# Second phase of a four-phase kernel: two row tiles per turn, the small products and the vector pieces dealt to new places

**Profiler page.** How to read it: one execution, slowest core, us unless ns; L and a number is a source line. 1 busy time by engine, 2 the same in 40 slices (tenths; PEclk the granted TensorE clock), 3 DMA queues, 4 the chain that set the end, 5 groups by cost and what they waited for, 6 DMA issues and landing times. The chain is left out here.

```text
span 2362.3 us, 50381 instructions
## 1 busy us (share of the span) xinstructions
PE 2058.8 (87%) x16753; PEld 1050.3 (44%) x16753; DVE 1772.4 (75%) x3160; ACT 1489.6 (63%) x3202; POOL 1147.8 (49%) x1244
## 2 busy tenths in 40 slices
PE   6999978999999999999999999947888888888865
PEld 3666642344434444344443444423444444444343
DVE  6788755787887878878788787768888887888444
ACT  5777634766666666666666666623776776777631
POOL 4455413676445764457644576012454554554400
PEclk9999987999999999999999999966999999999977
DMA  2000000000000000000000000011212121212065
GB/s 81 2 2 2 2 16 0 1 1 0 0 0 0 0 0 0 0 0 0 0 0 0 0 0 1 1 27 55 62 51 60 49 60 49 62 52 58 4 224 178
DMA packets 69610, 65.03 MB, mean 28 GB/s; under 512 B 9153, under 2 KB 59938, under 8 KB 69410
## 3 DMA queue, kind: packets, MB, share of 16 engines
q1 hardware_dynamic: 68498, 61.70, 8.7%
q10 hardware_dynamic: 912, 0.79, 0.1%
HBM read 44.90 MB, written 17.56 MB: 26 GB/s over the span
## 5 line engine op out<-in xcount | busy, mean ns | idle before, releaser
L775 ACT ACTIVATE b_probT<-banks 128x512 f32<-128x512 f32 x512 | 305.9, 598 | 320.9 <-PE banks L864 320.5
L728 POOL TENSOR_TENSOR b_vprod<-b_xvg,b_wv 128x2560 f32<-128x2560 f32 x62 | 277.8, 4480 | 451.2 <-DVE b_wv L983 448.7
L1704 DVE TENSOR_REDUCE c_nmax<-banks 128x2 f32<-128x1024 f32 (+3 forms) x512 | 402.7, 817 | 96.2 <-PE banks L1578 92.3
L954 DVE TENSOR_REDUCE b_nmax<-banks 128x2 f32<-128x1024 f32 x256 | 312.3, 1220 | 194.1 <-PE banks L854 188.9
L764 ACT ACTIVATE b_prob<-banks,b_nmax 128x512 f32<-128x512 f32 x512 | 352.2, 688 | 20.0 <-DVE b_nmax L954 18.7
L1392 POOL TENSOR_SCALAR_AFFINE_SELECT c_ex<-c_ex 128x256 f32<-128x256 f32 x512 | 201.8, 406 | 318.7 <-ACT c_ex L1466 215.1
L864 PEld LDWEIGHTS banks<-ident,b_prob 128*128 128x128 f32 x2048 | 228.9, 141 | 261.8 <-issue 186.5
L1466 ACT ACTIVATE c_ex<-banks 128x512 f32<-128x512 f32 x512 | 277.6, 595 | 96.7 <-PE banks L1593 93.6
L864 PE MATMUL banks<-ident,b_prob 128*128 128x128 f32 x2048 | 312.5, 280 | 6.7 <-ACT b_prob L764 0.4
L875 PE MATMUL banks<-b_probT,b_v 128*64 128x512 f32 x1024 | 275.5, 616 | 29.2 <-issue 19.8
L854 PE MATMUL banks<-b_k,b_q 64*128 64x512 f32 x1024 | 293.9, 652 | 2.9 <-ACT b_prob L764 2.2
(11 more groups left out here) (259 smaller groups left out, 3577.9 us busy)
## 6 DMA issues: line engine op xcount, KB each, us to landing
d_w<-in_L_ffn_w SPq DMA_DIRECT2D x16, 1024.0 KB, 15.3
c_stack<-c_parts SPq DMA_DIRECT2D x186, 64.0 KB, 2.0
c_k<-c_stack SPq DMA_DIRECT2D x124, 96.0 KB
c_q<-c_stack SPq DMA_DIRECT2D x64, 96.0 KB
x<-in_L_attn_x SPq DMA_DIRECT2D x16, 256.0 KB, 2.8
out<-x SPq DMA_DIRECT2D x16, 256.0 KB, 3.7
d_b<-in_L_ffn_w SPq DMA_DIRECT2D x8, 256.0 KB
c_q<-c_shifts SPq DMA_DIRECT2D x64, 12.0 KB
```

The costliest lines, as they stand in the source:

```text
L728: own.only(nc.gpsimd.tensor_tensor(vprod[:, :, :, :], xvg[:, i, 0:VC].rearrange("p (a e k) -> p a e k", a=1, e=E).to_broadcast([P, H, E, DH]),
L775: nc.scalar.activation(probT[:, hh, i, :], PS[:, TURN + hh, :], ACT.Copy).then_inc(turned_taken, 1)
L954: nc.vector.tensor_reduce(nmax[:, pr % 2, i, :], PS[:, 2 * (i % 2):2 * (i % 2) + 2, :], AX.X, ALU.max, negate=True).then_inc(max_ready, 1)
L1704: last = nc.vector.tensor_reduce(nmax[:, hf, t, hh:hh + 2], PS[:, buf:buf + 2, c0:c0 + (t + 1) * P], AX.X, ALU.max, negate=True)
```

**Old kernel.**

| what | value |
|---|---|
| time, median of 3 runs | 2365.1 us (2362.16 to 2367.97) |
| profiled execution: time, span | 2364.02 us, 2362.3 us |
| PE busy over the whole span | 2058.8 us, 87% |
| DVE busy | 1772.4 us, 75% |
| ACT busy | 1489.6 us, 63% |
| POOL busy | 1147.8 us, 49% |
| exponentials, L764, 512 of them | 352.2 us, 688 ns each |
| copies of turned tiles, L775, 512 | 305.9 us, 598 ns each |
| row maxima, L954, 256 | 312.3 us, 1220 ns each |
| POOL's value products, L728, 62 | 277.8 us, 4480 ns each |

**Computes.**

```python
x = x + _L0_attn_ref(_layernorm(x), ...)
# the second phase: h = 8, dh = 64, e = 5, SEL = 2
x = x + _L0_ffn_ref(_layernorm(x), Wq, Wk, Ws, Wd, Wv, Wo)
...
    q = (x @ Wq).reshape(b, t, h, dh).transpose(0, 2, 1, 3)
    k = (x @ Wk).reshape(b, t, h, dh).transpose(0, 2, 1, 3)
    gl_v = (x @ Ws).reshape(b, t, h, e)
    wv = _topk_mask(gl_v, SEL) * jax.nn.sigmoid(gl_v)
    xv = jnp.einsum('btd,edk->btek', x, Wv)
    v = jnp.einsum('bthe,btek->bhtk', wv, xv)
    probs = jax.nn.softmax(jnp.einsum('bhid,bhjd->bhij', q * scale, k), axis=-1)
    attn = jnp.einsum('bhij,bhjd->bihd', probs, v)
    mask_o = _topk_mask((x @ Wd).reshape(b, t, h, e), SEL)
    out = jnp.einsum('bthe,bthk,ekd->btd', mask_o, attn, Wo)
...
x = x + _L1_attn_ref(_layernorm(x), ...)
x = x + _L1_ffn_ref(_layernorm(x), ...)
```

**Modification.**

- TensorE does two row tiles in one go: both scores first, then value product, two turns, value product, two turns, with the small products at new places between them. ScalarE and VectorE follow: the two row maxima come one after the other, and ScalarE's exponentials, copies and small copies have a new order.
- USES and PIECES are dealt anew. The statistics and the normalised rows (`stats`, `xn`), and with them POOL's power, now lie between places 1 and 4; POOL's values begin after `pick`, now at 10 instead of 9.
- POOL's value product is two instructions of 4 heads each instead of one of 8.
- `attT`, the attended tile, has two buffers; its copy waits until the small product that read the buffer last is done (`read_by`). The scores wait for the small products that they need (`taken_for`), no longer for all of the batch before.

```diff
-    USES = {0: "back2", 2: "xnT", 3: "v0", 4: "v1", 5: "v2", 6: "v3", 8: "q0", 9: "k0", 10: "back3", 12: "q1",
-            13: "k1", 14: "y0", 15: "y1", 16: "y2", 17: "out", 18: "back0", 20: "q2", 21: "k2", 26: "back1",
-            28: "q3", 29: "k3"}
-    PIECES = {0: ["prodA2"], 1: ["prodB2"], 2: ["first_sum2"], 3: ["second_sum2"], 4: ["take_v0"],
-              7: ["beats", "count1", "count2"], 8: ["take_v1", "count3", "count4"], 9: ["pick"],
-              10: ["prodA3"], 11: ["prodB3"], 12: ["first_sum3"], 13: ["second_sum3"], 14: ["stats"],
-              16: ["weights0"], 18: ["add_out", "prodA0"], 19: ["prodB0"], 20: ["second_sum0"],
-              24: ["weights1"], 26: ["prodA1"], 27: ["prodB1"], 28: ["first_sum1"], 29: ["second_sum1"],
-              30: ["weights2", "weights3", "xn"]}
+    USES = {0: "xnT", 1: "v0", 2: "back2", 4: "v1", 5: "v2", 6: "v3", 7: "q0", 9: "k1", 10: "q1", 11: "q2", 13:
+            "back3", 16: "k0", 18: "y0", 19: "y1", 20: "y2", 21: "out", 22: "back0", 24: "back1", 29: "q3", 30:
+            "k3", 31: "k2"}
+    PIECES = {1: ["stats"], 2: ["prodA2", "prodB2"], 4: ["first_sum2", "xn"], 6: ["take_v0", "beats", "count1",
+              "count2"], 8: ["count3", "count4", "take_v1"], 10: ["pick"], 11: ["second_sum2"], 13: ["prodA3",
+              "prodB3", "first_sum3"], 16: ["second_sum3"], 18: ["weights0"], 19: ["weights1"], 23: ["add_out",
+              "prodA0", "prodB0"], 25: ["second_sum0", "prodA1"], 26: ["prodB1"], 27: ["weights2"], 28:
+              ["first_sum1"], 29: ["weights3"], 31: ["second_sum1"]}
...
+    def taken_for(pr, kind, b):
+
+        if kind == "first":
+            return misc_base(kind, b)
+        last = max(ORDER.index(name) for name in ("q%d" % pr, "k%d" % pr, "out"))
+        return misc_base(kind, b) - (len(ORDER) - 1 - last)
...
-        attT = sb("attT", [P, S])
+        attT = sb("attT", [P, 2, S])
...
-                    own.only(nc.gpsimd.tensor_tensor(
-                        vprod[:, :, :, :],
-                        xvg[:, i, 0:VC].rearrange("p (a e k) -> p a e k", a=1, e=E).to_broadcast([P, H, E, DH]),
-                        wv[:, i, :].rearrange("p (h e a) -> p h e a", h=H, a=1).to_broadcast([P, H, E, DH]),
-                        ALU.mult))
+                    for h0 in (0, H // 2):
+                        heads = slice(h0, h0 + H // 2)
+                        own.ran(nc.gpsimd.tensor_tensor(
+                            vprod[:, heads],
+                            xvg[:, i, 0:VC].rearrange("p (a e k) -> p a e k", a=1, e=E).to_broadcast([P, H // 2, E, DH]),
+                            wv[:, i, :].rearrange("p (h e a) -> p h e a", h=H, a=1)[:, heads].to_broadcast([P, H // 2, E, DH]),
+                            ALU.mult))
+                    own.sync()
...
-                own = Chain(pool, pool_steps, b * (4 * T) + n_start)
+                own = Chain(pool, pool_steps, b * (5 * T) + n_start)
+                rstd_of(b + 2)
                 pool.wait_ge(gates_ready, b + 2)
-                values(own, b + 1, (0, 1))
-                rstd_of(b + 2)
-                values(own, b + 1, (2, 3))
-            own = Chain(pool, pool_steps, (B - 2) * (4 * T) + n_start)
+                values(own, b + 1, range(T))
+            own = Chain(pool, pool_steps, (B - 2) * (5 * T) + n_start)
...
-            def pair_att(g):
+            def pair_att(g, pr, turned):
+
                 act.wait_ge(in_att, g + 1)
-                nc.scalar.activation(attT[:, :], PS[:, ATT, :], ACT.Copy).then_inc(attT_ready, 1)
+                if turned is not None:
+                    act.wait_ge(in_misc, turned)
+                nc.scalar.activation(attT[:, pr % 2, :], PS[:, ATT, :], ACT.Copy).then_inc(attT_ready, 1)
...
+            def read_by(b, p, kind):
+
+                name = (None, "back2", "back3", "back0")[p]
+                if name is None:
+                    return misc_base(kind, b)
+                return None if skipped(name, kind) else number(name, kind, b) + 1
...
-                    for a in range(STEPS):
-                        i, hh = a // 2, a % 2
-                        if a == STEPS - 1 and not (kind == "first" and p == 0):
-                            pair_att(g - 1)
+                    ahead = p + 1 < PAIRS or kind != "last"
+                    place["pair"] = np_
+
+                    def move(i, hh):
                         take_turned(g, i, hh)
-                        name, n = use_at(p * STEPS + a, kind, b)
+
+                    def exp_ahead(i, hh):
+                        if ahead:
+                            exp(nb * PAIRS + np_, i, hh, not (kind == "first" and p == 0))
+
+                    def small(at):
+                        name, n = use_at(p * STEPS + at, kind, b)
                         if name:
                             run_use(name, batch_of(name, b), n)
-                        if p + 1 < PAIRS or kind != "last":
-                            place["pair"] = np_
-                            exp(nb * PAIRS + np_, i, hh, not (kind == "first" and p == 0))
+
+                    for i in range(0, T, 2):
+                        small(2 * i)
+                        small(2 * i + 1)
+                        exp_ahead(i, 0)
+                        move(i, 0)
+                        move(i, 1)
+                        small(2 * i + 2)
+                        exp_ahead(i, 1)
+                        exp_ahead(i + 1, 0)
+                        if i == T - 2 and not (kind == "first" and p == 0):
+                            pair_att(g - 1, (p - 1) % PAIRS, read_by(b, p, kind))
+                        exp_ahead(i + 1, 1)
+                        move(i + 1, 0)
+                        small(2 * i + 3)
+                        move(i + 1, 1)
...
-                        nb, np_, k_taken = b, p + 1, misc_base(kind, b)
+                        nb, np_, k_taken = b, p + 1, taken_for(p + 1, kind, b)
                     else:
                         nb, np_, k_taken = b + 1, 0, 0 if kind == "last" else number("k0", kind, b) + 1
-                    for i in range(T):
-                        if p + 1 < PAIRS or kind != "last":
-                            scores(nb * PAIRS + np_, np_, i, k_taken, True)
-                        if p:
-                            attend(b, g - 1, p - 1, i, not (kind == "first" and p == 1))
-                        elif kind != "first":
-                            attend(b - 1, g - 1, PAIRS - 1, i, True)
-                        for hh in range(2):
-                            turn(g, p, i, hh, started)
-                            name, n = use_at(p * STEPS + 2 * i + hh, kind, b)
+                    for i0 in range(0, T, 2):
+                        def small(a):
+                            name, n = use_at(p * STEPS + 2 * i0 + a, kind, b)
                             if name:
                                 run_use(name, batch_of(name, b), n)
+
+                        def meet(i):
+                            if p:
+                                attend(b, g - 1, p - 1, i, not (kind == "first" and p == 1))
+                            elif kind != "first":
+                                attend(b - 1, g - 1, PAIRS - 1, i, True)
+
+                        if p + 1 < PAIRS or kind != "last":
+                            scores(nb * PAIRS + np_, np_, i0, k_taken, True)
+                            scores(nb * PAIRS + np_, np_, i0 + 1, k_taken, True)
+                        small(0)
+                        meet(i0)
+                        small(1)
+                        turn(g, p, i0, 0, started)
+                        turn(g, p, i0, 1, started)
+                        small(2)
+                        meet(i0 + 1)
+                        turn(g, p, i0 + 1, 0, started)
+                        turn(g, p, i0 + 1, 1, started)
+                        small(3)
...
-                    if a % 2 == 0 and (p + 1 < PAIRS or kind != "last"):
-                        pair_max(nb * PAIRS + np_, np_, a // 2)
+                    if a % 4 < 2 and (p + 1 < PAIRS or kind != "last"):
+                        pair_max(nb * PAIRS + np_, np_, a // 4 * 2 + a % 4)
```

More of the change, by code:

```diff
@@ L840, in _ @@
             batch(B - 1, "last")
-            pair_att(B * PAIRS - 1)
+            pair_att(B * PAIRS - 1, PAIRS - 1, misc_base("last", B - 1) + count("last"))
             for n, name in enumerate(EPILOGUE):
@@ L897, in run_use @@
                     for i in range(T):
-                        last = nc.tensor.transpose(misc[:, i * P:(i + 1) * P], attT[:, i * P:(i + 1) * P], ident[:, :])
+                        last = nc.tensor.transpose(misc[:, i * P:(i + 1) * P], attT[:, int(name[4]) % 2, i * P:(i + 1) * P], ident[:, :])
                 elif name[0] == "y":
```

**After the run.** Faster: a run takes 4.0% less time than it did.

The changed kernel takes 2269.5 us (median of 4 runs, 2266.79 to 2271.43) against 2364.5 us of the kernel before in the same comparison: the ratio is 0.9596, with a 95% interval of 0.9585 to 0.9608. That is 95.0 us less, 4.0%.

The account below looks back on a forecast made before the run. The prediction took TensorE's busy time as the bound, with only its idle time removable: 2365 us less 40 for that less 3 for VectorE gives 2322 us, range 2285 to 2370.

Parts of the forecast that it names:

- the phase: The stretch of the kernel before where the change acts, 384.4 to 1544.0 us, some 1160 us in 16 batches.
- TensorE sets the pace in this phase: From 1000 to 1200 us TensorE is busiest: 186.18 of 200 us, against 157.81 for VectorE.
- Only its gaps can go, about 80 us, and half of them will: TensorE keeps all its products; its idle 13.8 us in 200, about 80 us, can shrink by some 40 us, a guess.
- The sum: Whole-kernel forecast: 2365 us less 40 for TensorE's idle time less 3 for VectorE, 2322 us.
- a ring of scores, maxima, exponentials and turns: Engines wait in turn over one row tile, causing TensorE's idle time; two row tiles give twice the time, some 9 us.
- Halved products and moved pieces spare VectorE 1 us a batch, a few us in all: VectorE's holds by POOL fall to some 2.2 us, and statistics and rows move to where POOL rests; 3 us counted.
- The other side: ScalarE's early small copies and loaded VectorE at places 4 to 11 could lose 0.3 us 128 times, giving 2403 us.
- double turns: Turns of two row tiles in one go on TensorE, 128 counted; a possible loss of 0.3 us each.

Follow-up runs that it names:

- the slowest three: Three variants of the changed kernel: old tables with POOL's new order, 2476.8 us; second tile's scores behind first tile's turns, 2463.3 us; that with maxima apart too, 2417.2 us.

**Why the prediction was right in direction and wrong in size.**

**The main cause.** The 95.0 us come from two row tiles in one go on TensorE, ScalarE and VectorE, together with tables of places dealt for that order; neither does it alone. With one row tile at a time and the new tables the kernel took 2376.9 us, with two row tiles and the old tables 2390.1 us, both above the 2364.5 us before; with both it takes 2269.5 us. (TensorE's clock was at 1.2 GHz for 44 and 58 us of the phase in those two runs; by estimate that is at most 22 and 29 us, so neither would have gained more than some 12 us without it.) Together they take away most of TensorE's stops: the waits that the profile lists for it between 600 and 1400 us fell from 50.7 to 15.3 us. POOL's product in halves is a third part that pays only with them: put back whole it costs 30.9 us.

**"TensorE sets the pace in this phase": right.** Its idle time in the phase fell from 13.8 to 4.7 us in 200, and nearly all the gain, 96.5 us, lies in the phase.

**"Only its gaps can go, about 80 us, and half of them will": the step that failed.** The sum had 40 us for TensorE, and it gained 97.3 us of the profiled span. The step took TensorE's busy time for work that stays. The idle time fell by 58.3 us, more than the half, but the busy time of the same 16753 matmuls fell by 39.0 us as well: the turns (transposes of the probabilities) from 312.5 to 276.6 us, the scores from 293.9 to 273.9 us. Four turning matmuls on their own are recorded as 0.66 us, eight in one go as 1.04 us; each time something stops TensorE, the tail of the last record, whose end is modelled, counts as busy though nothing streams behind it. So 80 us was no upper bound. Counted from start to start, one row tile takes 4.62 us before and 4.23 us after, which is some 99 us in 256. The Trainium skill says in "TensorE: Matmul & The Clock Gate", section "Step-by-step: what each phase is for", that the drain of one matmul overlaps the fill of the next, so that an isolated one costs more than one in a stream. The trace agrees: the turning matmuls stand 0.11 us apart in a stream, and each record lasts 0.27 us.

**"The gaps come from a ring of scores, maxima, exponentials and turns, and two row tiles give it more time": true of ScalarE and VectorE, but TensorE's own gaps hardly stood in that ring.** ScalarE's waits for turns fell from 112.7 to 27.3 us in 400, VectorE's for scores from 56.0 to 6.8 us. But of the 50.7 us that the profile lists as TensorE's waits before, 600 to 1400 us, 30.5 stood at the small products that share one bank, mostly until ScalarE had copied the one before, 20.0 at value products, 0.2 at turns and none at scores. The prediction took waits of the two other engines for TensorE's. The new order and tables put more of TensorE's work between two small products and ahead of a value product, and these waits are gone but for 8.1 us at the turns of the output `y`.

The prediction also gave the whole gain to the order and saw in the new tables only a few us of VectorE. With the old tables the order stopped TensorE twice in each batch, for 2.4 and 2.8 us, by estimate some 83 us in all, at the turns of the normalised rows and of `y`, which waited for VectorE. And with the second tile's scores behind the first tile's turns the kernel took 2417.2 us even with VectorE's maxima apart as well, so the order as it stands needs both scores ahead.

**"Halved products and moved pieces spare VectorE 1 us a batch, a few us in all": wrong twice.** VectorE's work grew by 31.7 us, 2.0 us a batch: 64 tiny products of weights went from 53.7 to 83.6 us in all, their median from 200 to 970 ns, as more of them now meet POOL's work. And the halves are worth 30.9 us in this order, not three: with the whole product a weight product of 40 elements lasted up to 4475 ns, with halves up to 2324 ns, and ScalarE's waits for maxima were 25.7 us in 400 instead of 11.5. That VectorE, 90% busy, had no room to make late maxima good is argued from this. In the kernel before, with VectorE at 79%, halves alone spared VectorE 31 us of these products and gave 2373.5 us, no gain. The Trainium skill says in "SBUF — State Buffer", section "Who interferes with whom", that a VectorE instruction with two SBUF inputs contends with a GpSimd instruction that reads SBUF, and that the port pair that they share is an exclusive lock. The trace agrees: of the 64 weight products of the kernel after, the 60 that overlap an instruction of POOL last 760 ns or more and end within 0.25 us of the end of one, and the other four take at most 201 ns.

**The other side** (ScalarE's small copies ahead of the first exponential, VectorE full at places 4 to 11, 2403 us) didn't come as a loss on the whole: of TensorE's waits after, 600 to 1400 us, 8.1 us stand at the turns of `y`, later in the batch, and 7.2 us at scores that wait for exponentials, 0.7 us a batch and not 0.3 us in each of 8 double turns. A loss of this kind came with the old tables. The second attended buffer and the looser wait of the scores weren't tried alone; they were in both runs that changed only the order or only the tables, so by themselves they don't give the gain, and what they add to it stays open.

**What to carry to other kernels.**

A busy share of TensorE was no floor here: count from the start of one matmul to the start of the next, since a stop adds the tail of a record to the busy time, and compare that spacing with the spacing inside a stream. Look for the gaps of the busiest engine in its own waits: long waits of other engines need not be its gaps. An order of work and the places of the small pieces in it are one choice: try them together, as each alone may lose. A shorter hold of a shared resource paid here with the held engine nearly full (30.9 us), and nothing with the same engine at 79%.

**What the runs showed of the hardware that was not expected.**

TensorE's granted clock can fall after a short stop. With two row tiles and the old tables, TensorE stood still for 2.16 us ahead of the turned rows. Its timeline there, and the granted clock by stretches (the third number from the end):

```profile
920.09 1.11 PE L925 MATMUL banks<-ident,b_xn 128*128 128x128 f32 x4 [2.16 <-DVE b_yprod L1063]
921.13 1.98 PE L914 MATMUL banks<-b_probT,b_v 128*64 128x512 f32 x4
...
951.63 0.63 PE L943 MATMUL banks<-ident,b_y 128*128 128x128 f32 x4 [2.78 <-DVE b_y L1079]
952.19 1.08 PE L914 MATMUL banks<-b_probT,b_v 128*64 128x512 f32 x4
```

```profile
918.00:920.00 2.00, 0.00 (x0) 0.00 (x0) 2.00 (x3) 0.62 (x2) 0.00 (x0) 1.00 0.00 0
920.00:921.00 1.00, 0.91 (x4) 0.72 (x4) 1.00 (x1) 0.00 (x0) 0.00 (x0) 0.52 0.00 0
921.00:923.00 2.00, 2.00 (x5) 0.30 (x4) 1.85 (x2) 1.76 (x5) 0.00 (x0) 0.50 0.00 0
...
951.50:954.00 2.50, 2.37 (x15) 1.42 (x16) 2.31 (x9) 1.71 (x4) 2.40 (x2) 1.00 0.00 0
```

After that stop the clock stood at 0.50 of full speed, the level of 1.2 GHz, and the value product took 1.98 us instead of 1.08 us. After a longer stop of 2.78 us in the same batch it stayed at 1.00, and the value product took 1.08 us. So a stop of this length sometimes costs more than itself. It adds up in the kernels that stop TensorE more: the clock was at the lower level for 44 us of the phase with the new tables alone, 58 us with the order alone and 133 to 154 us in the slowest three, against 3 us before and 8 us after.

The other surprise was the place of one small product: with the third pair's queries four places later the kernel took 2256.8 us, 12.7 us less than the change under study. TensorE's wait at the turns of `y`, 8.1 us in 800 in the changed kernel, is gone there. In the changed kernel ScalarE stands before a copy of queries until later scores are made, 8.5 us in 400, as its waits show (second row; gone there too); the first row is a wait that both kernels have. That the one wait makes the other is not shown:

```profile
ACT b_q L816 <- PE banks L931: 14.8, 6, 2.5
...
ACT b_q L816 <- PE banks L891: 8.5, 6, 1.4
```
